# Which engine's block opens the chains of sums in a three-layer feature-interaction kernel

**Profile.** How to read it: one execution, slowest core, us unless ns; L and a number is a source line. 1 busy time by engine, 2 the same in 40 slices (tenths; PEclk the granted TensorE clock), 3 DMA queues, 4 the chain that set the end, 5 groups by cost and what they waited for, 6 DMA issues and landing times.

```text
span 720.9 us, 16917 instructions
## 1 busy us (share of the span) xinstructions
PE 681.6 (95%) x3101; PEld 485.2 (67%) x3101; DVE 564.1 (78%) x1520; ACT 455.5 (63%) x1444; POOL 490.4 (68%) x428
## 2 busy tenths in 40 slices
PE   0888999999989999999989999999999999999998
PEld 0455767666766777667777777667787777777763
DVE  3566999899748989999748998799948998989800
ACT  1346667777546876777546776677637776768802
POOL 6768688868747788868737788767748555556600
PEclk9899999999999999999999999999999999999999
DMA  8512030302103030202103021211202020210000
GB/s 281 184 53 60 5 99 8 97 11 81 27 14 94 6 99 10 86 21 72 36 7 101 7 85 23 76 31 45 64 3 87 19 77 25 70 33 1 2 1 0
DMA packets 34940, 37.87 MB, mean 53 GB/s; under 512 B 18109, under 2 KB 21181, under 8 KB 34566
## 3 DMA queue, kind: packets, MB, share of 16 engines
q1 hardware_dynamic: 29702, 35.32, 15.4%
q0 software_dynamic: 5120, 1.32, 1.7%
HBM read 9.49 MB, written 0.00 MB: 13 GB/s over the span
## 4 chain that ended last, share of the span: by engine, by line
PE 74%; issue 10%; POOL 5%; DVE 5%; ACT 2%; DVEq 2%; DMA 1%; POOLq 0%; ACTq 0%
PE ps L805 49%; PE ps L771 12%; PE ps L786 5%; DVE acc L682 4%; PE ps L780 4%; POOL acc L392 3%; PE ps L871 2%; POOL emb L373 1%; POOL emb_first L367 1%; DMA emb_first<-in_tables,rows_first 1%; DVEq L269 1%; PE ps L895 1%; ACT tmp_z L514 1%; DVE x2t L651 1%; PE ps L740 1%
## 5 line engine op out<-in xcount | busy, mean ns | idle before, releaser
L392 POOL TENSOR_TENSOR acc<-acc,tmp_z 128x512 f32<-128x512 f32 x256 | 331.0, 1293 | 155.5 <-ACT tmp_z L514 141.8
L514 ACT ACTIVATE tmp_z<-ps,x0t 128x128 f32<-128x128 f32 x1024 | 292.6, 370 | 142.2 <-PE ps L805 123.6
L682 DVE SCALAR_TENSOR_TENSOR acc<-ps,x0t,acc 128x128 f32<-128x128 f32 x1152 | 327.1, 343 | 53.4 <-PE ps L805 40.4
L805 PE MATMUL ps<-k1h,x1h 128*128 128x512 f32 x640 | 309.1, 483 | 9.8 <-DVE acc L682 5.5
L805 PE MATMUL ps<-k1l,x1h 128*128 128x512 f32 x640 | 254.0, 397 | 0.0
L805 PE MATMUL ps<-k1h,x1l 128*128 128x512 f32 x640 | 253.5, 396 | 0.0
L805 PEld LDWEIGHTS ps<-k1h,x1h 128*128 128x128 f32 x640 | 120.8, 189 | 71.7 <-DVE acc L682 32.7
L373 POOL DMA_INDIRECT emb<-in_tables,rows_now x140 | 133.8, 956 | 32.2 <-issue 12.2
L805 PEld LDWEIGHTS ps<-k1l,x1h 128*128 128x128 f32 x640 | 121.4, 190 | 42.3 <-issue 19.2
L805 PEld LDWEIGHTS ps<-k1h,x1l 128*128 128x128 f32 x640 | 121.1, 189 | 29.6
L771 PE MATMUL ps<-p,k0w 120*128 120x512 f32 x224 | 118.1, 609 | 0.9 <-DVE p L624 0.9
(11 more groups left out here) (62 smaller groups left out, 187.7 us busy)
## 6 DMA issues: line engine op xcount, KB each, us to landing
v<-u SPq DMA_DIRECT2D x315, 80.0 KB
k1raw<-in_k SPq DMA_DIRECT2D x1, 2560.0 KB, 13.2
k2w<-in_k SPq DMA_DIRECT2D x1, 2560.0 KB
emb<-in_tables,rows_now POOLq DMA_INDIRECT x140
diag<-x0t SPq DMA_DIRECT2D x128, 10.0 KB
w<-in_W_top SPq DMA_DIRECT2D x1, 768.0 KB
consts<-in_consts SPq DMA_DIRECT2D x1, 564.0 KB, 4.7
w<-in_W_top SPq DMA_DIRECT2D x1, 512.0 KB
```

What stands on the lines that cost most here:

```text
L392: nc.gpsimd.tensor_tensor(acc[:, n % 2, ACC:, :], acc[:, n % 2, ACC:, :], tmp_z[:, (adds(k) - 1) % TMP_RING, :, :], ALU.add).then_inc(s_ad ...
L514: last_ = nc.scalar.activation(out[:, r, :], ps[:, k % BLK_BANKS, r * H:(r + 1) * H], ACT.Copy, scale=x0t[:, q % 2, n, m:m + 1])
L682: nc.vector.scalar_tensor_tensor(out=out, in0=src, scalar=factor, in1=out, op0=ALU.mult, op1=ALU.add).then_inc(s_y4, 1)
L805: mm = nc.tensor.matmul(ps[:, k % BLK_BANKS, :], x_[:, q % 2, cols], w_[:, R * b:R * (b + 1), :].rearrange("p m o -> p (m o)"), start=(i = ...
```

**Old kernel.**

| what | value |
|---|---|
| median of 3 runs | 719.6 us (719.37 to 720.44) |
| time of the profiled execution | 722.76 us |
| its span in the profile | 720.9 us |
| TensorE (PE) busy | 681.6 us, 95% of the span |
| VectorE (DVE) busy | 564.1 us, 78% |
| GpSimd (POOL) busy | 490.4 us, 68% |
| ScalarE (ACT) busy | 455.5 us, 63% |
| TensorE weight loads (PEld) busy | 485.2 us, 67% |

**Computes.**

```python
x = x0                                   # (B=512, M=40, D=16)
for k in (k0, k1, k2):                   # (128, h, 40)
    x = jnp.einsum('bhd,bmd,ohm->bod', x, x0, k)
    outputs.append(jnp.sum(x, axis=-1))
z = jnp.concatenate(outputs, axis=1)
h = jnp.concatenate([z, dense_ctx], axis=1)
h = jnp.maximum(h @ W_top1 + b_top1, 0.0)
h = jnp.maximum(h @ W_top2 + b_top2, 0.0)
y = h @ W_top3
```

**Change tried.** ScalarE's blocks become the 1st, 3rd, 5th, 7th and 9th of a group, VectorE's the 2nd to 10th. ScalarE's first block writes the two planes of VectorE's chains and two of the planes of GpSimd (numbers 0, 1, 4 and 5 of `acc`). VectorE then has no first block of its own kind: it waits for ScalarE's first block and adds all its products. ScalarE's second block writes the first two of its planes directly into `acc` (2 and 3) and the other two into `tmp_z`, so GpSimd adds half as many elements for it. After ScalarE's last block GpSimd also adds planes 4 and 5 to 2 and 3, and `x2t` sums four planes (0 to 3) where it summed six. The sum moves from slot 3 to 4, the contraction from 7 to 9, and the start of layer 3 from 29 to 30.

```diff
@@ -59,7 +59,7 @@
 BLOCKS = M // R
 SLOTS = NG * BLOCKS
 TSLOTS = CHUNKS * SLOTS
-SHARE = "YZYZYZYZYZ"
+SHARE = "ZYZYZYZYZY"
 BLK_BANKS = 4
 TMP_RING = 4
 ACC = 2
@@ -70,8 +70,8 @@
 AT_PAIRS = [5 + 4 * i for i in range(K1B)]
 MM_LAG = 4
 AT_X1 = 35
-AT_G = 7
-AT_FINAL = 3
+AT_G = 9
+AT_FINAL = 4
 AT_TURN = 34
 AT_SPLIT = 25
 HALF_SLOTS = TSLOTS // 2
@@ -79,7 +79,7 @@
 GATHER_AT = [GATHER_FROM + j * 37 // 10 for j in range(HK)]
 FIRST_AHEAD = 6
 FIRST_AT = [j * 20 // (HK - FIRST_AHEAD) for j in range(HK - FIRST_AHEAD)]
-AT_L3 = 29
+AT_L3 = 30
 L3_STEP = 5
 AT_L3_END = AT_L3 + M // L3_STEP
 
@@ -105,11 +105,31 @@
     return sum(share(x) == kind for x in range(k + 1))
 
 
+def last_of(k):
+
+    return share(k) not in [share(x) for x in range(k + 1, (k // BLOCKS + 1) * BLOCKS)]
+
+
 def adds(k):
 
     if k < 0:
         return adds(k + TSLOTS) - adds(TSLOTS - 1)
-    return sum(share(x) == "Z" and not first_of(x) for x in range(k + 1))
+    return sum((not first_of(x)) + last_of(x) for x in range(k + 1) if share(x) == "Z")
+
+
+def add_of(k):
+
+    return adds(k) - last_of(k % TSLOTS)
+
+
+def tmp_of(k):
+
+    return sum(share(x) == "Z" and not first_of(x) for x in range(k)) % TMP_RING
+
+
+def second_of(k):
+
+    return [share(x) for x in range(k // BLOCKS * BLOCKS, k)].count(share(k)) == 1
 
 
 def first_of(k):
@@ -134,7 +154,8 @@
 NMISC = sum(len(misc_items(q, False)) for q in range(CHUNKS))
 
 
-assert NADD % TMP_RING == 0 and TSLOTS % BLK_BANKS == 0 and CHUNKS * K1B % P1_RING == 0 and CHUNKS * K1B % V_RING == 0
+NTMP = sum(share(x) == "Z" and not first_of(x) for x in range(BLOCKS))
+assert NTMP == TMP_RING and TSLOTS % BLK_BANKS == 0 and CHUNKS * K1B % P1_RING == 0 and CHUNKS * K1B % V_RING == 0
 
 
 def misc_of(q, what, i, last):
@@ -388,10 +409,16 @@
                         n = k // BLOCKS
 
                         wait_alone(pool, s_z4, t * NZ + (BASE + count("Z", k)))
-                        wait_alone(pool, s_add, t * NADD + (BASE + adds(k) - 1))
-                        nc.gpsimd.tensor_tensor(acc[:, n % 2, ACC:, :], acc[:, n % 2, ACC:, :],
-                                                tmp_z[:, (adds(k) - 1) % TMP_RING, :, :],
-                                                ALU.add).then_inc(s_add, 1)
+                        wait_alone(pool, s_add, t * NADD + (BASE + add_of(k) - 1))
+                        r = R // 2 if second_of(k) else 0
+                        nc.gpsimd.tensor_tensor(acc[:, n % 2, ACC + r:, :], acc[:, n % 2, ACC + r:, :],
+                                                tmp_z[:, tmp_of(k), r:, :], ALU.add).then_inc(s_add, 1)
+                        if last_of(k):
+
+                            wait_alone(pool, s_add, t * NADD + (BASE + add_of(k)))
+                            nc.gpsimd.tensor_tensor(acc[:, n % 2, ACC:ACC + R // 2, :],
+                                                    acc[:, n % 2, ACC:ACC + R // 2, :],
+                                                    acc[:, n % 2, ACC + R // 2:, :], ALU.add).then_inc(s_add, 1)
 
                     near = k % HALF_SLOTS
                     if first and k < HALF_SLOTS:
@@ -504,14 +531,16 @@
                         if first_of(k):
 
                             wait_alone(act, s_x2t, t * TG + (BASE + g))
-                            out = acc[:, g % 2, ACC:, :]
+                            outs = [acc[:, g % 2, r if r < ACC else ACC + r, :] for r in range(R)]
                         else:
 
-                            wait_alone(act, s_add, t * NADD + (BASE + adds(k) - TMP_RING))
-                            out = tmp_z[:, (adds(k) - 1) % TMP_RING, :, :]
+                            wait_alone(act, s_add, t * NADD + (BASE + add_of(k - BLOCKS)))
+                            outs = [tmp_z[:, tmp_of(k), r, :] for r in range(R)]
+                            if second_of(k):
+                                outs[:R // 2] = [acc[:, g % 2, ACC + r, :] for r in range(R // 2)]
                         for r in range(R):
                             m = R * b + r
-                            last_ = nc.scalar.activation(out[:, r, :], ps[:, k % BLK_BANKS, r * H:(r + 1) * H],
+                            last_ = nc.scalar.activation(outs[r], ps[:, k % BLK_BANKS, r * H:(r + 1) * H],
                                                          ACT.Copy, scale=x0t[:, q % 2, n, m:m + 1])
                         last_.then_inc(s_z4, 1)
                     if q % 2 == 0 and not (last and q == CHUNKS - 2):
@@ -648,7 +677,7 @@
                 wait_alone(dve, s_y4, t * (R * NY) + (BASE + R * count("Y", k)))
                 wait_alone(dve, s_add, t * NADD + (BASE + adds(k)))
                 wait_alone(dve, s_misc, contracted)
-                nc.vector.tensor_reduce(x2t[:, slot, :], acc[:, slot, :, :].rearrange("p r h -> p h r"),
+                nc.vector.tensor_reduce(x2t[:, slot, :], acc[:, slot, 0:ACC + R // 2, :].rearrange("p r h -> p h r"),
                                         AX.X, ALU.add).then_inc(s_x2t, 1)
 
             def tile(t, last):
@@ -668,19 +697,15 @@
                         done = BASE + R * (count("Y", k) - 1)
                         if first_of(k):
 
-                            wait_alone(dve, s_x2t, t * TG + (BASE + g))
+                            wait_alone(dve, s_z4, t * NZ + (BASE + count("Z", k)))
                         for r in range(R):
                             m = R * b + r
                             out = acc[:, g % 2, r % ACC, :]
-                            src = ps[:, k % BLK_BANKS, r * H:(r + 1) * H]
-                            factor = x0t[:, q % 2, n, m:m + 1]
-                            if first_of(k) and r < ACC:
-                                nc.vector.tensor_scalar(out, src, factor, None, ALU.mult).then_inc(s_y4, 1)
-                            else:
-
-                                wait_alone(dve, s_y4, t * (R * NY) + (done + r - ACC + 1))
-                                nc.vector.scalar_tensor_tensor(out=out, in0=src, scalar=factor, in1=out,
-                                                               op0=ALU.mult, op1=ALU.add).then_inc(s_y4, 1)
+
+                            wait_alone(dve, s_y4, t * (R * NY) + (done + r - ACC + 1))
+                            nc.vector.scalar_tensor_tensor(out=out, in0=ps[:, k % BLK_BANKS, r * H:(r + 1) * H],
+                                                           scalar=x0t[:, q % 2, n, m:m + 1], in1=out,
+                                                           op0=ALU.mult, op1=ALU.add).then_inc(s_y4, 1)
                     if b == AT_FINAL:
                         final(t, g, contracted(g - 3))
                     if not (last and q == CHUNKS - 1):
```

**After the run.** New time over old: 1.0176, so slower.

The changed kernel takes 731.97 us (median of 4 runs, 730.79 to 733.8), the kernel before 719.49 us beside it: ratio 1.0176, 95% interval 1.0149 to 1.0204. It is slower by some 12.5 us, above the forecast range.

The account below looks back on a forecast made before the run. TensorE's queue was taken as the bound, VectorE close behind. Gains of 4 us (x2t waits) and about 2 us (VectorE's products), less perhaps 0.3 us in each of three tiles, made about 5 us: 714.5 us, range 708.5 to 720.

Parts of the forecast that it names:

- the moved contraction: Sum moved from slot 3 to 4, contraction from 7 to 9: 4 of TensorE's 5.7 us of x2t waits counted as gained.
- The gain on VectorE: x2t sum over four planes, not six: 1.53 us becomes about 1.02, some 32 us back in 64 groups, mostly worth nothing.
- The 2 us hoped for: About 2 us gained from TensorE's 5.5 us of waits for VectorE's products and the stalls it hides.
- The way to the other side: ScalarE's contraction copy before its opening block delays VectorE: 0.1 us in each of 64 groups, about 724 us; slower 0.16.
- Layer 3's wait: Layer 3 at slot 30 directly follows slot 29's contraction and waits for its copy, perhaps 0.3 us in each of three tiles.
- GpSimd's half adds: Per group, three whole adds and two half ones of an estimated 0.65 us; sum stays near 5.2 us, plus one handover.

**Why the prediction was wrong.**

The forecast was 714.5 us (708.5 to 720), faster by 5; measured were 731.97 us, ratio 1.0176 (1.0149 to 1.0204).

**The main cause.** The moved slots carry most of the loss. The kernel before with only the three slots moved ran at 1.0171 of itself (1.0128 to 1.0214); the new data path with the slots left alone ran at 1.005 (1.0028 to 1.0071). Which of the three slots does it was not run apart; the waits point at the contraction's: slot 7 of a group became slot 9, and for the last group of a chunk that is slot 39, the last before the next chunk. ScalarE's queue then has the contraction's copy (0.74 us) and its opening block (1.15 us) between the chunk's first block and the copy that starts the next layer 1: that copy starts 2.41 us after the chunk's first block, where it started at 1.44. Both parts of the change delay it: with the new data path alone it started at 2.14, with the moved slots alone at 1.87. The first layer-1 product follows the copy by 5.5 us in the changed kernel, and by as much in the five runs that keep the new data path and ScalarE's order.

TensorE meets this twice. After the first block of a chunk a matmul waits for the contraction's copy through a counter they share: the step there is 1.39 us, was 0.80. Summed over the 16 chunks of the two profiled executions this step is 21.2 us, was 12.6, which is 8.6 of the 11.1 us between their spans. And TensorE stands at the first layer-1 matmul, whose product starts at 7.91 us after the chunk's first block and not at 7.04: the matmul started 0.05 to 0.17 us after its product had ended, before 0.5 to 1.2 us. With the new data path alone it stands there too, but the matmul starts at 8.39 us, as before (8.42), for the contraction still fills the time ahead of it; in the changed kernel it starts at 8.66 with the contraction behind it.

That the two waits stand on one late chain: the first lifted alone gave nothing (1.0173), the layer-1 matmul moved one block later gave part (1.0099), both together brought the time to 1.0076 (1.0047 to 1.0105). The last two intervals overlap, so the first wait's own share is seen in the steps and not in the time: 0.99 us after the first block, where with the layer-1 matmul alone moved it was 1.38.

What is left, over half a per cent, is not explained. It hangs on the moved slots: the new data path with the slots left alone and the layer-1 matmul one block later ran at 0.999 (0.9965 to 1.0016), level with the kernel before. Part of it stands at the end of a tile: with both waits lifted the last step of the 4th, 8th and 12th chunks is still 2.22, 1.86 and 1.01 us, before 1.28, 0.92 and 0.70; some 0.3 us of each is the contraction's own work, the rest was not followed up. Layer 3's slot stands in the same chunks, so that it and the sum's slot are without a share is not shown.

**The step that failed: the moved contraction was counted only as a gain.** The prediction put 4 us to its credit, from waits of TensorE for `x2t`, and no cost for where the last contraction of a chunk would land. The waits did go (5.7 us, none on TensorE after). But the prediction did not ask what stands in the queues at slot 39, where the next chunk begins, and there the runs showed the loss: the three moved slots alone cost 1.71%.

**The gain on VectorE** was sized right and did not pay. The sum of planes fell from 1531 to 1073 ns (estimated 1.02 us), VectorE's busy time from 564.1 to 529.9 us. But VectorE's blocks now come after ScalarE's opening block, and it waited 51.7 us for that. The 2 us hoped for from TensorE's waits for VectorE's products did not come: they went from 5.5 to 8.8 us, though its weight loads' went from 32.7 to 24.0, and the new data path with the slots left alone was 0.5% slower than the kernel before.

**The way to the other side**, a slower kernel, was named at the right place, ScalarE's copy of the contraction right before the block that opens both chains, with VectorE waiting for ScalarE. Its size was not right, nor its chance (0.16), and its sum does not come out: 0.1 us in each of 64 groups is 6.4 us, which against the gain of 5 gives some 721 us and not the 724 named. The cost does not fall in each group: it falls at the chunk starts inside a tile, about 0.6 us each, where ScalarE's next copy feeds a transfer and a product, and where TensorE itself waits for the contraction's copy. A run that put ScalarE's next copy ahead of its opening block shows how tight VectorE's chain is: the copy started 0.64 us earlier, the product 0.61 us later, and the time rose to 740.3 us (1.0256).

**The smaller terms.** Layer 3's wait, put at 0.3 us in each of three tiles, is 0.6 us in all on TensorE. GpSimd's half adds take 0.74 us where 0.65 were estimated, so its group comes to 3 x 1.29 + 2 x 0.74 = 5.4 us, not 5.2.

**What to carry to other kernels.**

Before an instruction is moved by two slots, look at the last place of the loop that the move reaches: an order that is free in the middle can be the tail of one stage standing in front of the head of the next, in three queues at once. A wait that is lifted and gives nothing has not been proved harmless; see whether the engine now waits at the next product of the same chain. And work saved on an engine is worth something only where the others wait for that engine: here VectorE's sums gave back 29.7 us, and the kernel with this shorter sum and unmoved slots was still 0.5% slower.

**What the runs showed of the hardware.**

The sum of planes reads one element of each plane in turn, 512 bytes apart. From 768 to 512 elements it lost 458 ns, 1.79 ns an element. A sum by VectorE over 512 elements that lie in order in PSUM (layer 1's, with 32 results) took 0.68 us in both kernels, the sum over 512 elements in planes (with 128 results) 1.07 us. The Trainium skill (Vector Engine (DVE) Microarchitecture Reference, section 5.2, Measured stream behaviour on trn2) gives 1.73 ns an element for a program with two sources of which one hops 4 KiB at every element, and 1.04 for built-in operations. The 1.79 ns here lie near the first figure; that the hops are the cause is not shown by a run here, as the two sums differ in source and results as well.

A matmul of other work between the blocks can be worth its place: in the kernel before, moving the first layer-1 matmul of a chunk one block later, though its product had ended 0.5 to 1.2 us before the old place, cost 1.46% (1.0146, 1.0103 to 1.019).
